# Cross-attention and mixture of experts: the first loads swapped, the first values undivided, the last group's end divided

### What is the reference?

```python
def attention(hs, at, mask):                     # hs = layernorm(x)
    q, k, v = proj(hs, Wq, bq), proj(at, Wk, bk), proj(at, Wv, bv)
    scores = clip(q @ k.T / sqrt(16), -50, 50), masked to -50
    probs = softmax(scores); probs /= probs.sum(-1) + 1e-8
    delta = residual_scale * ((probs @ v) @ Wo.T + bo)
    return layernorm(delta) * ln_gamma + ln_beta
def ffn(x):                                      # x = layernorm(x)
    probs = softmax(x @ gate_w.T); rw, sel = top_k(probs, 2); rw /= rw.sum(-1)
    combine = zeros(T, 8) with rw added at sel
    h = gelu(x @ wd + bd) * combine
    return h @ wu + combine @ bu + gelu(x @ ws_d.T + bs_d) @ ws_u.T + bs_u
x = x + attention(layernorm(x), ctx, mask)
return x + ffn(layernorm(x))
```

### What does the change do?

On the SyncE queue the first context's load stands ahead of the first x's. TensorE makes both halves of the first values in one go, ahead of the transposes. In the last group, `experts_up` does the products with gc_hi for the first half alone, waits for all of gc_lo, and ends that half; then it does each tile of the second half whole. The last tile lies in another bank (`b_d[0]`), and each of the last two tiles has an addition and a transfer (128 KB) of its own.

```diff
--- before.py
+++ after.py
@@ -150,6 +150,13 @@
 
         b_bc_of = [(*b_bc, *b_d)] * (NG - 1) + [(*b_bc, b_sg, b_gt)]
         b_u = (banks[7], banks[0])
+
+        def u_tile(g, half, t):
+
+            if (g, half, t) == (NG - 1, 1, 1):
+                return b_d[0][:, 0:H]
+            return b_u[half][:, t * H:(t + 1) * H]
+
         b_ct = b_bc[0][:, 0:GR // 2].bitcast(bf16)
         b_lt = b_gt[:, 0:TPG * NE]
 
@@ -224,8 +231,8 @@
 
             xv = x.rearrange("(n p) d -> p n d", p=P)
             xs = x_sb[:, :].rearrange("p (n d) -> p n d", d=H)
+            load_ctx(0)
             nc.sync.dma_start(xs[:, 0:TPC], xv[:, 0:TPC]).then_inc(x0_in, 16)
-            load_ctx(0)
             nc.sync.dma_start(const_sb[:, :], ident_d).then_inc(ident_in, 16)
             nc.sync.dma_start(wq_sb[:, :, :], wq).then_inc(wq_in, 16)
             nc.sync.dma_start(xs[:, TPC:2 * TPC], xv[:, TPC:2 * TPC]).then_inc(x1_in, 16)
@@ -248,11 +255,15 @@
                     sp.wait_ge(ctx_lo_ready, c - 3)
                 load_ctx(c)
 
-            for j in range(NCH):
+            for j in range(NCH - 1):
                 sp.wait_ge(out_ready, j + 1)
                 nc.sync.dma_start(out[j * CH:(j + 1) * CH, :].rearrange("(t p) d -> p t d", p=P),
                                   chunk(y_sb, j).rearrange("p (t d) -> p t d", d=H)).then_inc(stored, 16)
-            sp.wait_ge(stored, 16 * NCH)
+            for t in range(TPC):
+                sp.wait_ge(out_ready, NCH + t)
+                n = (NCH - 1) * TPC + t
+                nc.sync.dma_start(out[n * P:(n + 1) * P, :], tile(y_sb, NCH - 1, t)).then_inc(stored, 16)
+            sp.wait_ge(stored, 16 * (NCH - 1 + TPC))
 
 
 
@@ -493,31 +504,51 @@
                     pe.wait_ge(out_ready, 2 * g)
                 else:
                     pe.wait_ge(t_ready, NCH)
+                if g == NG - 1:
+                    pe.wait_ge(g_ready, PM * g + 3)
                 for half in range(2):
                     for t in range(TPC):
                         tok = half * CH + t * P
-                        nc.tensor.matmul(b_u[half][:, t * H:(t + 1) * H], hs_sb[0:ONES + 1, g % 2, tok:tok + P],
-                                         w5_sb[:, :], start=t == 0, stop=False, skip_group_check=True)
+                        nc.tensor.matmul(u_tile(g, half, t), hs_sb[0:ONES + 1, g % 2, tok:tok + P],
+                                         w5_sb[:, :], start=t == 0 or (g, half) == (NG - 1, 1), stop=False, skip_group_check=True)
 
             def experts_up(g):
 
-                tiles = [(b_u[half][:, t * H:(t + 1) * H], slice(half * CH + t * P, half * CH + (t + 1) * P))
+                tiles = [(u_tile(g, half, t), slice(half * CH + t * P, half * CH + (t + 1) * P))
                          for half in range(2) for t in range(TPC)]
 
                 def add(o, w, m, last=False):
                     return nc.tensor.matmul(o, w, m, start=False, stop=last, skip_group_check=True)
 
-                for m in range(PM):
-                    pe.wait_ge(gc_hi_ready, PM * g + m + 1)
-                    for o, tok in tiles:
-                        add(o, gc_hi[:, m, tok], wup_hi[:, m, :])
-                        add(o, gc_hi[:, m, tok], wup_lo[:, m, :])
-                pe.wait_ge(gc_lo_ready, PM * (g + 1))
-                for n, (o, tok) in enumerate(tiles):
+                def add_hi(some, wait=False):
+                    for m in range(PM):
+                        if wait:
+                            pe.wait_ge(gc_hi_ready, PM * g + m + 1)
+                        for o, tok in some:
+                            add(o, gc_hi[:, m, tok], wup_hi[:, m, :])
+                            add(o, gc_hi[:, m, tok], wup_lo[:, m, :])
+
+                def add_lo(o, tok):
                     for m in range(PM):
                         done = add(o, gc_lo[:, m, tok], wup_hi[:, m, :], m == PM - 1)
-                    if n % TPC == TPC - 1:
-                        done.then_inc(u_psum, 1)
+                    return done
+
+                if g < NG - 1:
+                    add_hi(tiles, wait=True)
+                    pe.wait_ge(gc_lo_ready, PM * (g + 1))
+                    for n, (o, tok) in enumerate(tiles):
+                        done = add_lo(o, tok)
+                        if n % TPC == TPC - 1:
+                            done.then_inc(u_psum, 1)
+                else:
+                    add_hi(tiles[:TPC], wait=True)
+                    pe.wait_ge(gc_lo_ready, PM * (g + 1))
+                    for o, tok in tiles[:TPC]:
+                        done = add_lo(o, tok)
+                    done.then_inc(u_psum, 1)
+                    for o, tok in tiles[TPC:]:
+                        add_hi([(o, tok)])
+                        add_lo(o, tok).then_inc(u_psum, 1)
 
             def mix(g):
                 nxt = g < NG - 1
@@ -550,10 +581,9 @@
             pe.wait_ge(wk_in, 16)
             first_keys()
             pe.wait_ge(wv_in, 16)
-            values(0, range(1))
+            values(0)
             pe.wait_ge(ident_in, 16)
             transpose_h(0)
-            values(0, range(1, BPC // 2))
             pe.wait_ge(wq_in, 16)
             first_queries()
             pe.wait_ge(k0_ready, 2)
@@ -992,6 +1022,11 @@
                 V.tensor_tensor(chunk(y_sb, c), b_u[c % 2][:, :], chunk(y_sb, c),
                                 ALU.add).then_inc(out_ready, 1)
 
+            def write_tile(c, t):
+                dve.wait_ge(u_psum, c + t + 1)
+                V.tensor_tensor(tile(y_sb, c, t), u_tile(c // 2, c % 2, t), tile(y_sb, c, t),
+                                ALU.add).then_inc(out_ready, 1)
+
             def weigh_experts(g, m):
                 dve.wait_ge(bc_psum, g + 1)
                 dve.wait_ge(g_ready, PM * g + m + 1)
@@ -1034,7 +1069,8 @@
                     combine(g + 1)
                 else:
                     write(2 * g)
-                    write(2 * g + 1)
+                    for t in range(TPC):
+                        write_tile(2 * g + 1, t)
 
             V.memset(dent[:, :], 0.0).then_inc(warm_set, 1)
             dve.wait_ge(x0_in, 16)
```

### Where does the old version spend its time?

The page is one execution under the profiler, slowest core; times in us unless marked ns, Lnnn a source line. Parts: engine busy times, 40 slices in busy tenths (PEclk is TensorE's granted clock), DMA queues, the critical chain, the costliest instruction groups (busy, mean ns, idle before and its releaser), DMA issues.

```text
span 170.7 us, 4371 instructions
## 1 busy us (share of the span) xinstructions
PE 164.6 (96%) x1696; PEld 137.3 (80%) x1696; DVE 132.6 (78%) x381; ACT 121.1 (71%) x237; POOL 66.5 (39%) x124
## 2 busy tenths in 40 slices
PE   7999999999999999999999899999999999999992
PEld 5887769879798798787997768769877986896891
DVE  0849769879798798787966998999899852984643
ACT  3087689977989979979999975759687547805700
POOL 2353560774873846828346426054033200020000
PEclk9999999999999999999999999999999999999999
DMA  5979440020010200000000000000020030003003
GB/s 171 383 249 365 165 132 4 2 65 0 8 59 4 61 4 0 0 4 4 2 4 0 6 0 0 0 4 0 23 102 0 4 109 13 0 4 123 0 0 123
DMA packets 7133, 9.37 MB, mean 55 GB/s; under 512 B 625, under 2 KB 5194, under 8 KB 7114
## 3 DMA queue, kind: packets, MB, share of 16 engines
q1 hardware_dynamic: 6826, 8.58, 14.7%
q10 hardware_dynamic: 288, 0.52, 1.0%
HBM read 7.01 MB, written 2.10 MB: 53 GB/s over the span
## 4 chain that ended last, share of the span: by engine, by line
PE 80%; DVE 13%; ACT 2%; issue 2%; POOL 1%; POOLq 0%
PE bank L263 42%; PE bank_s L263 17%; PE bank L508 14%; PE bank L499 3%; DVE p_sb L815 3%; PE bank L273 3%; DVE h2t_lo L936 1%; PE bank L441 1%; DVE ctxn L830 1%; DVE y_sb L861 1%; DVE ctxn L834 1%; DVE sto L846 1%; ACT qbd L599 1%; DVE y_sb L858 1%; DVE st L866 1%
## 5 line engine op out<-in xcount | busy, mean ns | idle before, releaser
L815 DVE TENSOR_SCALAR p_sb<-e_sb,e_cap 128x512 f32<-128x512 f32 x32 | 20.0, 646 | 4.5 <-ACT e_sb L639 4.4
L716 ACT ACTIVATE g_sb<-bank_s,const_sb 128x512 f32<-128x512 f32 x16 | 11.0, 686 | 14.2 <-PE bank_s L263 14.1
L263 PE MATMUL bank_s<-qbd,kt_sb 64*128 64x128 f32 x256 | 18.6, 285 | 0.3 <-ACT e_sb L639 0.3
L639 ACT ACTIVATE e_sb<-bank_s 128x512 f32<-128x512 f32 x32 | 17.6, 604 | 1.7 <-PE bank_s L263 1.6
L599 ACT ACTIVATE qbd<-bank,bq_place,const_sb 128x256 f32<-128x256 f32 x30 | 14.5, 563 | 6.0 <-PE bank L263 5.9
L611 ACT ACTIVATE kt_sb<-bank,bk_par,const_sb 128x256 f32<-128x256 f32 x30 | 14.8, 602 | 5.2 <-PE bank L263 5.2
L263 PEld LDWEIGHTS bank_s<-qbd,kt_sb 64*128 64x128 f32 x256 | 15.5, 187 | 3.4 <-issue 2.1
L508 PE MATMUL bank<-wup_hi,gc_hi 128*128 128x256 f32 x64 | 15.8, 287 | 0.2 <-ACT gc_hi L721 0.2
L263 PE MATMUL bank<-wo_sb,ctxn 128*128 128x256 f32 x64 | 15.8, 390 | 0.0
L508 PE MATMUL bank<-wup_lo,gc_hi 128*128 128x256 f32 x64 | 15.2, 279 | 0.0
L1153 POOL TENSOR_SCALAR ve<-mv 128x2 f32<-128x2 f32 x8 | 1.5, 191 | 33.3 <-DVE mv L872 33.3
(11 more groups left out here) (159 smaller groups left out, 463.8 us busy)
## 6 DMA issues: line engine op xcount, KB each, us to landing
ctx_sb<-in_ctx_t SPq DMA_DIRECT2D x8, 256.0 KB, 2.9
out_y<-y_sb SPq DMA_DIRECT2D x8, 256.0 KB, 2.2
x_sb<-in_x SPq DMA_DIRECT2D x1, 1024.0 KB, 5.8
x_sb<-in_x SPq DMA_DIRECT2D x2, 256.0 KB, 4.3
x_sb<-in_x SPq DMA_DIRECT2D x1, 512.0 KB, 6.4
wdn_sb<-in_wdn SPq DMA_DIRECT2D x1, 512.0 KB
wup_sb<-in_wup SPq DMA_DIRECT2D x1, 512.0 KB
bgb_sb<-in_rows_bgb SPq DMA_DIRECT2D x1, 384.0 KB, 5.5
```

The costliest lines, as they stand in the source:

```text
L263: return nc.tensor.matmul(o, w, m, start=first, stop=last)
L639: nc.scalar.activation(e_sb[:, b % 2, :].rearrange("p (h r q) -> p r h q", h=KT, r=2), src[:, b % 2], ACT.Exp, scale=SCORE_SCALE).then_inc ...
L716: nc.scalar.activation(g_sb[:, m, :], b_d[m % 2][:, :], ACT.Gelu, bias=vec_sb[:, C_BD + m:C_BD + m + 1]).then_inc(g_ready, 1)
L815: V.tensor_scalar(p_sb[:, b, :, :, :].rearrange("p h j s -> p (h j s)"), e_sb[:, b % 2, :], e_cap[:, bass.ds(c * BPC + b, 1)], E_LO, ALU.m ...
```

### What were the times without the change?

| | before |
|---|---|
| median of three runs | 172.72 us |
| the profiled execution: time / span | 172.51 us / 170.7 us |
| TensorE matmul (PE) busy | 164.6 us, 96% |
| VectorE (DVE) busy | 132.6 us, 78% |
| ScalarE (ACT) busy | 121.1 us, 71% |
| chain of work that ended last | PE 80%, DVE 13%, ACT 2%, issue 2% |
| granted TensorE clock, mean | 0.998 of full |
| out_y transfers: eight of 256 KB, issue to landing | 2.2 us, median |

### What was predicted before the run?

The prediction took TensorE to bound the kernel at the start and in the last group. It summed 172.6 + 0.94 + 0.3 = 173.8 us and predicted 173.7 us, 172.5 to 174.6 eight times in ten.

### What happened to the run time?

About level: a run takes 0.47% more time than it did.

| | before | after |
|---|---|---|
| median, 13 runs each | 172.43 us (171.87 to 173.06) | 173.28 us (172.98 to 174.10) |
| ratio, 95% interval | | 1.0047 [1.0032, 1.0063] |
| profiled execution: time / span | 172.51 / 170.7 us | 173.28 / 171.5 us |
| first queries begin | 10.31 us | 11.02 us |
| last group's first expert product begins | 161.42 us | 161.99 us |

The kernel is 0.85 us slower by the medians, 0.8 us by the two spans. The table splits the 0.8: the start is 0.71 us late at the first queries, of which 0.57 us reaches the last group (VectorE's two caps p_sb around 21 us, which the chain runs through, take 1.94 us in place of 2.07; "caps" are the instructions that bound the attention's exponentials). From the last group's first product to the end of the span the kernel needs 171.5 - 161.99 = 9.51 us where it needed 9.28, so the end adds 0.23 us. Both spans are given to 0.1 us.

The account below looks back on a forecast made before the run.

Parts of the forecast that it names:

- undivided values push the transposes, the copy and the queries by 0.94 us: At the start: four matmuls ahead of the transposes delay them, ScalarE's copy and the queries by 0.94 us, TensorE idle in between.
- the later x has slack: At the start: loading the first x after the context was claimed to leave slack; no cost was put on it.
- an earlier context frees nothing that TensorE waits for: At the start: the first keys follow the warm-up matmuls without a wait, so landing the context earlier gains nothing.
- the forecast's own path: At the start: undivided values delay transposes, ScalarE's copy and queries, forecast at 0.94 us.
- the chain behind has no slack, so that the delay is carried to the end: Behind the first queries: no slack seen in the chain, so the whole 0.94 us reaches the end.
- The end, +0.3 us net: a new wait for gc_lo, against a smaller last addition and transfer: Last group: new wait of 0.8 to 0.9 us; addition 0.69 to 0.4, transfer 0.2 less; net +0.3 us.

### Why was the prediction right, and where it was not?

**The outcome.** 173.7 us was forecast, 173.28 measured, +0.85 us; the direction and the kind (within 1%) were right. The main cause is the start: the first queries begin 0.71 us later (11.02 for 10.31 us), 0.57 us of it reaches the last group, and the last group's end adds 0.23 us by the trace. In the traced execution the queries are late because the first x, now loaded second, lands 1.55 us later and its transposes wait for it, and because with the values undivided nothing hides ScalarE's copy of the transposes. Two things delay the queries, each by itself: with the loads swapped alone the kernel took 172.97 us against 172.40 (ratio 1.0038 [1.0020, 1.0055]), with the first values undivided alone 173.60 (1.0068 [1.0039, 1.0097]). They do not add (0.57 and 1.20 us alone, 0.85 for the whole change with its end), since both hold up the same step, the transposes and the copy that the queries wait for.

**The step that undivided values push the transposes, the copy and the queries by 0.94 us.** Right as a mechanism: alone it puts the queries 4.83 us after the first keys instead of 3.97, 0.86 us, with 0.78 us of TensorE idle for the copy. In the whole change it was not the term that bound the profiled execution: there TensorE had done the values and waited 0.35 us more for h_sb, the normalised x.

**The step that "the later x has slack".** This step failed. The slack was not worked out from the rows, and it was smaller than the delay. The x landed at 5.87 us in place of 4.32, because it is issued 0.44 us later and takes 4.7 us to land instead of 3.6, behind another 256 KB. Its statistics, rstd and h_sb follow in a row, so h_sb was ready 1.56 us later (9.47 for 7.91), and before the change the transposes began only 1.0 us after h_sb. With the loads swapped alone TensorE idled 1.25 us for it. When GpSimd's zeroing of another tile was taken out of the way of h_sb, which shortens that chain alone, the queries of the kernel with the loads swapped began at 10.60 instead of 11.07 us; it took 172.61 us against 172.24 (1.0015 [0.9996, 1.0033]), though by the runs alone this is not clear of the swap's 1.0038. In the whole change the same edit gave nothing back (173.57 us, 1.0067 [1.0042, 1.0092]): in its traced execution the transposes followed the undivided values without a wait.

**The step that an earlier context frees nothing that TensorE waits for.** Nearly right for the trace at hand: the keys followed the warm-up without a wait. They did begin 0.70 us earlier after the change, but in both kernels right behind the warm-up matmuls, the last of which ran faster in the execution after: 379 ns for one instruction at the least, 474 before.

```profile
L263 PE MATMUL bank<-dent x12: 474/634/795, 1.2 to 6.0; 128*128 128x256 f32 x12
```

```profile
L274 PE MATMUL bank<-dent x12: 379/634/793, 1.2 to 5.4; 128*128 128x256 f32 x12
```

These are minimum, median and maximum in ns of the warm-up's instructions, before (first) and after; the spans from first to last start are 1.2 to 6.0 and 1.2 to 5.4 us. The granted clock reads 1.00, that is 2.4 GHz, over the first 14 us of both, so that column does not show the step. The Trainium skill's page "TensorE: Matmul & The Clock Gate", Part 1, says that the moment at which a warming engine reaches full speed differs from run to run of the same kernel; the spread of the warm-up's end over these traces agrees with that, and the first keys began between 5.31 and 6.46 us in eight traces with one and the same warm-up. With the old order of loads and a warm-up that ended early, the keys once waited 0.31 us for the context, so the earlier context is worth some tenths in such executions. That is less than what the later x costs.

**Which limit binds.** The warm-up's end decides between the two delays, and the 0.71 us sets a late one before (first keys at 6.34 us) against an early one after (5.64). With the values undivided alone the transposes began 3.45 us after the first keys (9.74 and 6.29 us), the queries 4.83 us after them. An estimate from these rows: had the keys begun at 6.34 us after the change too, the transposes would have begun at 9.79 us, later than the 9.61 us at which the late x let them begin, and the queries at 11.17, 0.86 us late by the forecast's own path. The whole change with the zeroing moved early shows such a case: keys at 6.39, queries at 11.22 us. How often each case comes is not shown, as one execution of each kernel was traced. The runs are in keeping with it: with the loads swapped alone, where the x decides, they lie within 0.41 us (172.85 to 173.26), those of the kernel before beside them within 1.41 (171.75 to 173.16).

**The step that the chain behind has no slack, so that the delay is carried to the end.** Off by 0.14 us: 0.71 us at the queries, 0.57 at the last group.

**The end, +0.3 us net: a new wait for gc_lo, against a smaller last addition and transfer.** Right. The new wait came as forecast: the first half's 16 products with gc_hi are done before VectorE has completed gc_lo, and TensorE's weight loads wait 0.83 us. Against it stand an addition of 0.42 us for 0.69 and a tail behind it of 2.16 us for 2.54, for 0.23 us net by the trace. In seven traces the stretch from the last group's first product to the end of the span is 9.28 to 9.32 us with the old end (four kernels) and 9.48 to 9.51 with the new one (three). With the new end alone the runs could not tell it from none (1.0008 [0.9985, 1.0030]), and with the wait taken out by the old order of products the trace shows 0.37 us less than that, the runs 172.17 us against 172.40, again too little to tell from none (1.0000 [0.9979, 1.0021]). So the end's share is shown by traces, not by times.

**What made the number come out.** 0.94 was forecast for a start whose cost in the traces was 0.57 by another path, and 0.3 for an end of 0.23. The sum (172.6 + 0.94 + 0.3 = 173.8 us) also set out from 172.6, where the kernel before has a median of 172.43 over 13 runs; it came out over 0.5 us too high, the forecast of 173.7 us 0.4. The path through x was missing, and it is luck that it cost about as much as the path that was forecast.

### What carries over to other kernels?

When two loads at the start change places, follow the one that becomes later through every engine to the step that needs it, and set its new time against that step's start; the slack is a difference of two rows, not an impression. When work is put in front of a hand-over between two engines, look for what it used to hide behind it. And two delays of one step are tried one at a time, since taking away either alone may give back nothing while the other stands.

### What did the runs show of the hardware?

A VectorE instruction that takes 0.4 us took 1.12 us where it started together with a GpSimd zeroing of 0.95 us. Minimum, median and maximum in ns of the two h_sb instructions, in the kernel after and in the swapped kernel with the zeroing moved early:

```profile
L1090 DVE TENSOR_SCALAR h_sb<-x_sb,mv,rstd x2: 394/758/1121, 8.0 to 9.1; 128x256 f32<-128x256 f32 x2
```

```profile
L1054 DVE TENSOR_SCALAR h_sb<-x_sb,mv,rstd x2: 407/410/412, 8.3 to 8.6; 128x256 f32<-128x256 f32 x2
```

In the kernel after, the first instruction took the 1.12 us, from 8.03 us, and the chain shows the second only at 9.07 us, when the zeroing (8.05 to 9.00) was over. The Trainium skill's page "SBUF — State Buffer", section "SBUF: two separate sides", says that VectorE, in a mode that uses two ports, and GpSimd share one pair of ports as an exclusive lock, which the one that comes second waits for until the other instruction ends. These rows agree in that the VectorE instruction ended 0.15 us after the zeroing; no row shows in which mode it ran or which engine held the lock. Before the change the same collision was there (1.12 us for the first of the two) and cost nothing in the traced execution, as the transposes came 1.0 us after h_sb.

Two transfers of 128 KB issued 1.4 us apart landed after 1.7 us (median); issued 0.5 us apart they took 2.1, nearly what one of 256 KB took (2.2). In the second case one of 256 KB had also been issued only 0.4 us ahead of them, in the first 1.15 us ahead, so which of the two neighbours held them up is not shown.
